# Moving small work into a Householder loop, reordering a refinement, and adding fill products before an aggregation

## The diff under test

The reciprocals of the row scales are taken two columns at a time within Householder steps 64 to 125; three columns are left for the end. The entries of E_rep are made before those of D_rep, with fewer waits. ScalarE makes the two halves of level_D. On TensorE the product that forms U comes before the one that spreads the eigenvalues; UT is formed in bank 6; in the second refinement the product of U with itself comes last of four. The sign chain works on whole signs, and UT is updated first and signed afterwards. Eight fill products instead of four stand before the transposition of UT, and three new ones after it.

```diff
@@ scalar
+            act.wait_ge(width_set, 1)
+            act.activation(level_D[:, 0, :], D_rep[:, :], ACT.Copy, scale=es[:, 15:16]).then_inc(diagonal_set, 1)
+            act.activation(level_D[:, 1, :], D_rep[:, ::-1], ACT.Copy, scale=es[:, 15:16]).then_inc(diagonal_set, 1)
             act.wait_ge(levels_set, 1)
@@ tensor
+            pe.wait_ge(vt_ready, 1)
+            pe.matmul(bank[4][:, 0:N], QT[:, :], VT[:, :], start=True, stop=True).then_inc(e_ten, 1)
             pe.wait_ge(lam_in, 1)
             pe.matmul(bank[7][:, 0:N], ones[:, :], deg_row[:, :], start=True, stop=True).then_inc(lam_out, 1)
-            pe.wait_ge(vt_ready, 1)
-            pe.matmul(bank[4][:, 0:N], QT[:, :], VT[:, :], start=True, stop=True).then_inc(e_ten, 1)
-            pe.matmul(bank[5][:, 0:N], VT[:, :], QT[:, :], start=True, stop=True).then_inc(e_ten, 1)
+            pe.matmul(bank[6][:, 0:N], VT[:, :], QT[:, :], start=True, stop=True).then_inc(e_ten, 1)
             for r in range(REFINE):
...
                 pe.matmul(bank[4][:, 0:N], lap[:, :], U[:, :], start=True, stop=True).then_inc(rf_AU, 1)
-                pe.matmul(bank[3][:, 0:N], U[:, :], U[:, :], start=True, stop=True).then_inc(rf_S, 1)
                 if last:
                     pe.matmul(bank[1][:, 0:N], U[:, :], BQ[:, 1, :], start=True, stop=True).then_inc(basis_done, 1)
+                else:
+                    pe.matmul(bank[3][:, 0:N], U[:, :], U[:, :], start=True, stop=True).then_inc(rf_S, 1)
                 pe.wait_ge(rf_in, 3 * r + 2)
                 pe.matmul(bank[5][:, 0:N], U[:, :], AU[:, :], start=True, stop=True).then_inc(rf_C, 1)
+                if last:
+                    pe.matmul(bank[3][:, 0:N], U[:, :], U[:, :], start=True, stop=True).then_inc(rf_S, 1)
...
-            keep_clock(4, 3)
+            keep_clock(8, 3)
             pe.wait_ge(vec_signed, 1)
             pe.transpose(bank[4][:, 0:N], UT[:, :], ident[:, :]).then_inc(e_ten, 1)
+            keep_clock(3, 3)
             pe.wait_ge(eig_done, 1)
@@ vector, in the Householder loop
                 at_signs = own(v.scalar_tensor_tensor(flipped, tail[:, :], NONE, at_most, ALU.is_le, ALU.not_equal))
+                if k >= H:
+                    done = slice(2 * (k - H), 2 * (k - H) + 2)
+                    own(v.reciprocal(gam_rep[:, done], inv_gam[:, done]))
                 v.wait_ge(norm_done, k + 1)
@@ vector, after it
-            step(v.reciprocal(gam_rep[:, 0:N - 1], inv_gam[:, 0:N - 1]))
+            ROWS_LEFT = 2 * (NSTEP - H)
+            step(v.reciprocal(gam_rep[:, ROWS_LEFT:N - 1], inv_gam[:, ROWS_LEFT:N - 1]))
+            groups = NSTEP // RESCALE * RESCALE
+            by_group = lambda a: a.rearrange("p (g r) -> p g r", r=RESCALE)
+            v.tensor_tensor(E_rep[:, NSTEP:N - 1], gam_rep[:, NSTEP:N - 1], xrow[NSTEP % 2][:, N - 1:N], ALU.mult)
+            v.tensor_tensor(E_rep[:, groups:NSTEP], inv_gam[:, groups + 1:NSTEP + 1], gam_rep[:, groups:NSTEP], ALU.mult)
+            v.tensor_tensor(by_group(E_rep[:, 0:groups])[:, :, 0:RESCALE - 1], by_group(inv_gam[:, 1:groups + 1])[:, :, 0:RESCALE - 1],
+                            by_group(gam_rep[:, 0:groups])[:, :, 0:RESCALE - 1], ALU.mult)
+            step(v.tensor_copy(E_rep[:, RESCALE - 1:NSTEP:RESCALE], inv_gam[:, RESCALE:N - 1:RESCALE]))
+            step(v.scalar_tensor_tensor(sizes[:, 1:N + 1], E_rep[:, :], -1.0, E_rep[:, :], ALU.mult, ALU.max))
             for i in range(2):
                 v.tensor_tensor(D_rep[:, i:N - 1:2], xrow[i][:, i:N - 1:2], gam_rep[:, i:N - 1:2], ALU.mult)
-            v.tensor_tensor(E_rep[:, NSTEP:N - 1], gam_rep[:, NSTEP:N - 1], xrow[NSTEP % 2][:, N - 1:N], ALU.mult)
-            step(v.tensor_tensor(E_rep[:, 0:NSTEP], inv_gam[:, 1:N - 1], gam_rep[:, 0:NSTEP], ALU.mult))
-            step(v.tensor_copy(E_rep[:, RESCALE - 1:NSTEP:RESCALE], inv_gam[:, RESCALE:N - 1:RESCALE]))
             v.wait_ge(qt_done, 1)
-            step(v.tensor_copy(D_rep[:, N - 1:N], bank[4][:, 0:1]))
-            v.sem_inc(qt_read, 1)
-
-            step(v.scalar_tensor_tensor(sizes[:, 1:N + 1], E_rep[:, :], -1.0, E_rep[:, :], ALU.mult, ALU.max))
+            v.tensor_copy(D_rep[:, N - 1:N], bank[4][:, 0:1]).then_inc(qt_read, 1)
...
+            v.tensor_scalar(es[:, 15:16], by_width, WIDTH, None, ALU.mult).then_inc(width_set, 1)
...
-            v.tensor_scalar(level_D[:, 0, :], D_rep[:, :], by_width, WIDTH, ALU.mult, ALU.mult)
...
-            v.tensor_scalar(level_D[:, 1, :], D_rep[:, ::-1], by_width, WIDTH, ALU.mult, ALU.mult)
...
+            v.wait_ge(diagonal_set, 2)
             link = sweep(((12,), (4, 5, 11), (4, 5, 11, 12), (7, 8, 9, 10, 11, 12, 13, 14)))
@@ vector, second refinement (the loop is written out) and signs, their new order
+            v.wait_ge(rf_AU, 2)
+            link.need(at_Ulam)
+            v.tensor_tensor(AU[:, :], bank[4][:, 0:N], zdn[:, :], ALU.subtract).then_inc(rf_in, 1)
+            norm_aggr(0, 1)
+            norm_eps(0, 1)
+            v.wait_ge(basis_copied, 1)
+            link(v.tensor_tensor(sums, zt[:, CUT:N:CUT], sgn_E, ALU.mult))
+            at_sums = link.mark(v.tensor_tensor(sums, sums, zt[:, CUT - 1:N - 1:CUT], ALU.add))
+            v.wait_ge(rf_S, 2)
+            link.need(at_UT)
+            v.scalar_tensor_tensor(gam[:, :], bank[3][:, 0:N], -0.5, half_ident[:, :], ALU.mult, ALU.add).then_inc(rf_gamma, 1)
+
+            v.wait_ge(rf_C, 2)
+            at_E = link.mark(v.tensor_tensor(E[:, :], bank[5][:, 0:N], rec[:, :], ALU.mult))
...
+            v.tensor_tensor(E[:, :], E[:, :], zup[:, :], ALU.mult).then_inc(rf_in, 1)
+            at_torn = link.mark(v.tensor_tensor(torn, torn, torn, ALU.mult))
+            link.need(at_quarters)
+            at_signs = link.mark(v.tensor_scalar(signs, signs, -2.0, None, ALU.mult))
...
-            at_sign = link.mark(v.tensor_scalar(sign, half_sgn_v[:, 0:1], -2.0, None, ALU.mult))
-            link.need(at_UT)
-            link.need(at_sign)
-            at_signed = link.mark(v.tensor_scalar(zdn[:, :], UT[:, :], sign, None, ALU.mult))
+            at_side = link.mark(v.copy_predicated(signs[:, 0:1], right_half, signs[:, 4:5]))
             norm_shift(0, 1)
-            v.wait_ge(rf_EU, REFINE)
-            link.need(at_signed)
-            v.scalar_tensor_tensor(UT[:, :], bank[6][:, 0:N], sign, zdn[:, :], ALU.mult, ALU.add).then_inc(vec_signed, 1)
+            v.wait_ge(rf_EU, 2)
+            v.tensor_tensor(UT[:, :], UT[:, :], bank[6][:, 0:N], ALU.add)
+            link.need(at_side)
+            link(v.copy_predicated(signs[:, 0:1], cut_holds[:, 1:2], signs[:, 3:4]))
+            v.tensor_scalar(UT[:, :], UT[:, :], signs[:, 0:1], None, ALU.mult).then_inc(vec_signed, 1)
```

More of the change, by code:

```diff
@@ L177, in build @@
         levels_set, levels_spread = sem("levels_set"), sem("levels_spread")
+        width_set, diagonal_set = sem("width_set"), sem("diagonal_set")
         cmp_ready, cmp_summed, cmp_read = sem("cmp_ready"), sem("cmp_summed"), sem("cmp_read")
@@ L878, in _ @@
             by_width = es[:, 17:18]
+            v.tensor_scalar(es[:, 15:16], by_width, WIDTH, None, ALU.mult).then_inc(width_set, 1)
             v.tensor_scalar(es[:, 14:15], es[:, 2:3], 1.0 / WIDTH, None, ALU.mult)
-            v.tensor_scalar(es[:, 15:16], by_width, WIDTH, None, ALU.mult)
             v.tensor_scalar(E_rep[:, :], E_rep[:, :], by_width, WIDTH, ALU.mult, ALU.mult)
-            v.tensor_scalar(level_D[:, 0, :], D_rep[:, :], by_width, WIDTH, ALU.mult, ALU.mult)
             step(v.tensor_scalar(es[:, 0:1], es[:, 0:1], -1e-5, by_width, ALU.add, ALU.mult))
             v.tensor_tensor(NE2[:, :], E_rep[:, :], E_rep[:, :], ALU.mult)
-            v.tensor_scalar(level_D[:, 1, :], D_rep[:, ::-1], by_width, WIDTH, ALU.mult, ALU.mult)
             step(v.tensor_scalar(es[:, 0:1], es[:, 0:1], WIDTH, -FIRST_STEP, ALU.mult, ALU.add))
@@ L1273, in _ @@
             couplings = E_rep[:, CUT - 1:N - 1:CUT]
-            sgn_E, sums, half_sgn_v, quarters, halves, torn, least_torn, sign = (
-                sg[:, i:j] for i, j in ((0, 7), (7, 14), (14, 21), (21, 25), (25, 27), (27, 30), (30, 31), (31, 32)))
+            sgn_E, sums, signs, quarters, halves, torn, least_torn = (
+                sg[:, i:j] for i, j in ((0, 7), (7, 14), (14, 21), (21, 25), (25, 27), (27, 30), (30, 31)))
             right_quarter, right_half, cut_holds = (chosen[:, i:j] for i, j in ((0, 2), (2, 3), (3, 6)))
@@ L1308, in _ @@
             norm_aggr(0, 0)
[L1310 to L1370, removed]
@@ new lines, in _ @@
+            v.wait_ge(rf_in, 1)
+            at_Ulam = link.mark(v.tensor_tensor(zdn[:, :], U[:, :], lam_row, ALU.mult))
+            link.need(at_differences)
+            link.mark(v.reciprocal(rec[:, 0:H], rec[:, 0:H]))
+            v.wait_ge(rf_AU, 1)
+            link.need(at_Ulam)
+            v.tensor_tensor(AU[:, :], bank[4][:, 0:N], zdn[:, :], ALU.subtract).then_inc(rf_in, 1)
+            v.wait_ge(e_ten, 7)
```

(74 more changed lines are left out.)

## The program it belongs to

```python
x = layernorm(x + gcn_lstm(x, adj, ...))          # two graph convolutions, LSTM windows of 1 to 4
# spectral layer
L_norm = d_inv_sqrt[:, None] * (diag(deg) - A) * d_inv_sqrt[None, :]
_, U = jnp.linalg.eigh(L_norm)                     # 128 x 128
agg = jnp.einsum('mn,bnd->bmd', U.T, features)
h = jax.nn.relu(agg @ W1 + b1)
x = layernorm(x + jnp.einsum('nm,bmd->bnd', U, h @ W2 + b2))
x = layernorm(x + split_adjacency_conv(x, ...))
x = layernorm(x + causal_attention(x, ...))
```

## Where the time went without the edit

| what | value |
|---|---|
| time, median of 3 runs | 468.15 us (468.01 to 468.34) |
| profiled execution | 468.24 us, span of its slowest core 466.4 us (cores 463.8 to 466.4) |
| busy share of VectorE, TensorE, ScalarE, GpSimd | 89%, 53%, 35%, 20% |
| end of the Householder loop, slowest core | about 288.5 us |
| start of the first aggregation, slowest core | 417.24 us |
| granted TensorE clock, slowest core, 411 to 412.5 us | 0.50 |
| the same, 413 to 416 us | 1.00 |
| the same, 416.5 to 423 us | 0.50 |
| the same, 423 to 424 us | 0.91 |

### Profiler output for the unedited kernel

The page is one execution under the profiler, slowest core; times in us unless marked ns, Lnnn a source line. Parts: engine busy times, 40 slices in busy tenths (PEclk is TensorE's granted clock), DMA queues, the critical chain, the costliest instruction groups (busy, mean ns, idle before and its releaser), DMA issues.

```text
span 466.4 us, 6415 instructions; the slowest of 8 cores (463.8 to 466.4 us)
## 1 busy us (share of the span) xinstructions
PE 244.9 (53%) x980; PEld 191.7 (41%) x980; DVE 417.1 (89%) x3254; ACT 162.4 (35%) x735; POOL 92.1 (20%) x167
## 2 busy tenths in 40 slices
PE   3355555565534344443333333686885850479883
PEld 1233333444423233332222222275774750367873
DVE  5999999999999999999999999998899999963466
ACT  2334344344344334323233322544352410034333
POOL 5222222222222222322222221000000000112301
PEclk9999999999999999999999999977788875568997
DMA  6500000000000000000000000000000000000001
GB/s 163 142 3 0 1 2 1 1 0 1 1 1 1 1 1 1 1 1 1 2 1 1 1 1 1 0 1 1 0 1 1 1 1 0 1 1 0 2 0 45
DMA packets 5149, 4.48 MB, mean 10 GB/s; under 512 B 466, under 2 KB 4084, under 8 KB 5108
## 3 DMA queue, kind: packets, MB, share of 16 engines
q1 hardware_dynamic: 5108, 4.08, 3.2%
HBM read 3.56 MB, written 0.52 MB: 9 GB/s over the span
## 4 chain that ended last, share of the span: by engine, by line
DVE 66%; PE 14%; POOL 11%; issue 5%; ACT 4%; POOLq 0%; DVEq 0%; ACTq 0%
POOL norm L437 10%; DVE xrow L853 6%; DVE hc L829 6%; DVE junk_v L846 5%; DVE hc L844 4%; DVE BQ L787 4%; PE bank L588 3%; DVE hc L838 3%; ACT junk_a L296 3%; DVE BQ L791 2%; PE bank L654 2%; DVE terms L1032 2%; DVE zt L815 2%; DVE upd L850 2%; DVE cmpb L1055 2%
## 5 line engine op out<-in xcount | busy, mean ns | idle before, releaser
L555 PE MATMUL bank<-BQ,prod 128*128 128x127 f32 (+62 forms) x252 | 87.0, 442 | 154.5 <-DVE zt L815 154.5
L555 PEld LDWEIGHTS bank<-BQ,prod 128*128 128x128 f32 x252 | 63.2, 311 | 182.9 <-DVE zt L815 181.8
L437 POOL TENSOR_TENSOR norm<-sumsq,half_col 128x1 f32<-128x1 f32 x126 | 72.7, 577 | 206.9 <-ACT junk_a L296 112.1
L298 ACT ACTIVATE junk_t<-xrow 128x126 f32<-128x126 f32 (+62 forms) x126 | 31.2, 247 | 79.3 <-DVE xrow L853 79.2
L588 PE MATMUL bank<-hid,WihT 128*128 128x128 f32 (+3 forms) x144 | 44.8, 475 | 10.7 <-DVE hid L928 9.0
L296 ACT ACTIVATE junk_a<-xrow 128x127 f32<-128x127 f32 (+62 forms) x63 | 17.8, 283 | 81.1 <-DVE xrow L853 80.0
L588 PEld LDWEIGHTS bank<-hid,WihT 128*128 128x128 f32 x144 | 32.9, 244 | 19.9 <-DVE hid L928 10.5
L329 ACT ACTIVATE gates<-bank,b_col 128x128 f32<-128x128 f32 (+3 forms) x72 | 27.4, 426 | 28.0 <-PE bank L595 21.9
L829 DVE SCALAR_TENSOR_TENSOR hc<-norm,hc,sumsq 128x1 f32<-128x1 f32 x126 | 27.7, 220 | 9.7 <-POOL norm L437 0.9
L791 DVE SCALAR_TENSOR_TENSOR BQ<-xrow,upd,BQ 128x127 f32<-128x127 f32 (+62 forms) x126 | 35.4, 281 | 0.0
L853 DVE SCALAR_TENSOR_TENSOR xrow<-xrow,hc,bank 128x127 f32<-128x127 f32 (+62 forms) x126 | 35.3, 280 | 0.0
(11 more groups left out here) (381 smaller groups left out, 677.0 us busy)
## 6 DMA issues: line engine op xcount, KB each, us to landing
xs<-in_x SPq DMA_DIRECT2D x2, 256.0 KB, 3.9
out<-wnat SPq DMA_DIRECT2D x4, 128.0 KB, 1.9
W_sb<-in_L_gnn_W SPq DMA_DIRECT2D x1, 192.0 KB, 3.1
Wqkv_sb<-in_L_gnn_Wqkv SPq DMA_DIRECT2D x1, 192.0 KB, 3.2
Wg_sb<-in_L_gnn_Wg SPq DMA_DIRECT2D x2, 64.0 KB
W_sb<-in_L_gnn_W SPq DMA_DIRECT2D x2, 64.0 KB, 2.9
adj_sb<-in_adj SPq DMA_DIRECT2D x1, 64.0 KB, 1.8
Wo_sb<-in_L_gnn_Wo SPq DMA_DIRECT2D x1, 64.0 KB, 2.9
```

Source lines behind the costliest of these rows:

```text
L298: act.activation(junk_t[:, q + 1:N], xrow[k % 2][:, q + 1:N], ACT.Square, accum_out=tail[:, :])
L437: pool.tensor_tensor(norm2[:, :], sumsq4[:, :], half_col[:, :], ALU.pow).then_inc(norm_done, 1)
L555: pe.matmul(bank_y[k % 2][:, q:N], prod[:, z:z + 1].broadcast_to([N, N]), BQ[:, 0, q:N], start=True, stop=True)\
```

## Forecast, written ahead of the run

VectorE was taken to bound the kernel until about 402 us, then single chains through TensorE and VectorE. The terms -1.3 + 0.2 + 0.6 - 0.5 - 1.4 = -2.4 us gave 465.8 us, range 464.2 to 467.6.

## On the chip

About level: a run takes 0.38% less time than it did.

| | before | changed |
|---|---|---|
| median of 6 runs | 467.91 us (467.76 to 468.34) | 466.38 us (465.93 to 466.60) |
| ratio, 95% interval | | 0.9962 (0.9952 to 0.9971) |
| spans of the cores, profiled execution | 463.8 to 466.4, mean 464.8 | 462.1 to 464.6, mean 463.5 |

The change makes the kernel faster by 0.38%, some 1.5 to 1.8 us. The profile after is that of core 1, its slowest.

The account below looks back on a forecast made before the run.

Parts of the forecast that it names:

- End of the loop: End of the Householder loop: shorter last reciprocal, fewer waits in the following chain and level_D on ScalarE, together -1.3 us.
- the 62 small reciprocals: Within the Householder loop: they fall where VectorE waits for GpSimd's norm; +0.2 us allowed for them.
- The product that forms U goes first: Before refinement: the eigenvalue product ends about 0.8 us later and VectorE reads it before copying U, +0.6 us.
- Refinement and signs: Refinement to the signed UT: last signing shorter and the other operations in the sign chain's gaps, -0.5 us.
- the other orders change little: In refinement: the other reorderings change little, as gam still stands ahead of E on VectorE; no size given.
- Fill products: Around UT's transposition: eight fills at 0.27 us and three more keep the clock high for aggregation and first linear layer, -1.4 us.
- The strongest way to the other side: At the fills: half clock, 0.43 us each, aggregation delayed 2.4 us, clock not raised in time, about 469.2 us; slower: 0.08.

## Looking back

### Why the prediction held in the time and missed in the fills

The time came out at 466.38 us; 465.8 was forecast, with a range of 464.2 to 467.6. The direction and the range held, but the gain was about two thirds of the one forecast, and its make-up was another: the fill products fell short by 1.0 us, and the end of the loop gave 0.4 us more than its share. That these two partly cancelled was luck.

**Main cause.** The gain comes from the end of the Householder loop. From there to the first sweep the mean over the cores fell from 6.42 to 4.92 us, and with this part alone on the kernel before, it was 4.92 as well and the kernel took 466.74 us against 468.23. The whole change took 466.38 against 467.91. All that was changed behind the eigenvectors nets nothing: from the scaling of the eigenvectors (zt) to the first residual of the spectral layer it takes 23.59 us before and 23.60 after.

**End of the loop.** Forecast was -1.3 us, with 0.2 us set aside for the 62 small reciprocals. It gave -1.50, and the reciprocals cost nothing visible: the loop ended at 288.44 before and 288.31 after, and the two operations around such a reciprocal start 0.27 us apart, against 0.25 without it, as VectorE waits there for GpSimd's norm anyway. The placement was right; two terms were sized wrongly. The last reciprocal gave 0.78 us and the two level_D operations 0.39, as forecast; E_rep ahead of D_rep with fewer waits gave 0.33 instead of 0.2, and the 0.2 set aside was not needed. From the last reciprocal's start to the reciprocal of the width it took 4.08 us before and 2.97 after, from there to the first sweep 2.34 and 1.95.

**The product that forms U goes first.** Forecast was +0.6 us, because VectorE still reads the eigenvalue row before it copies U. That was right in kind and measured +0.84; with only this order put back in the changed kernel, U was ready 0.84 us sooner.

**Refinement and signs.** From U to the signed UT it took 0.40 us less, where -0.5 was forecast. The step that the other orders change little failed in part: with the product of U with itself put second again in the changed kernel, UT was signed another 0.36 us sooner, since gam waits for that product (0.50 us in the changed kernel, 0.14 with this put back) and E for gam's place on VectorE. How much of the 0.40 is the new order is uncertain by 0.36 us: with the Householder part alone the same instructions as before took 11.41 us instead of 11.05.

**Fill products.** This is the step that failed. It said that eight fills at 0.27 us reach just past the end of the signs, and that the faster aggregation leaves -1.4 us. (From 414.21 us eight at 0.27 end at 416.4 and not at 416.5; and 2.5 less 0.4 is 2.1, of which 0.7 were taken off for cores whose clocks switch at other times, without a row for it.) Two things in it were wrong. The first is the clock: the 0.27 us were read on a core whose clock was up, and there the price holds or is a little high (eight took 1.95 us with the fills alone on the kernel before). In the changed kernel no core had it up when the fills began: eight took 3.38 to 3.62 us. The second is the room: the fills were laid into the old trace, in which they start 2.09 us ahead of the end of the signed UT, while the same change's shorter way to the signed UT leaves 1.07. Even on cores at the upper level, the transposition started 0.45 us behind the signed UT in every run with the new signs and eight fills. Together the transposition started 2.23 us behind the signed UT, on the mean, instead of 0.06. The faster products gave back 2.6 us (3.58 to 1.79 for the aggregation, 5.68 to 4.87 for what follows), so -0.4 was left. The fast products themselves were forecast well: 2.5 us.

The change's parts work against one another. The fills alone on the kernel before shorten the stretch from the scaling of zt to the first residual to 21.28 us, by 2.3, and the kernel took 465.93 us against 468.23, no less a gain than the whole change's; seven of eight cores there are at 2.4 GHz before the fills start. In that kernel TensorE has its products from 6.05 to 9.72 us behind the scaling of zt without a gap, and the clock rises around their end. In the changed kernel the run starts later, from 6.89 to 10.46, and ends in a wait of 0.38 us for gam, and the clock does not rise until 15.8 to 17.5. Putting back the eigenvalue product ahead of the one that forms U, or the product of U with itself to second place, brought the clock up early on one core of eight each, both together on four. That the later start and the wait are the reason is not shown: with the Householder part alone, and TensorE's order untouched, three of eight cores stayed at the lower level too. In the changed kernel the old four fills are the better number, by 1.1 us of this stretch (22.49 against 23.60).

The Trainium skill says in "TensorE: Matmul & The Clock Gate", section "What's actually happening", that the throttled state is the default and that activity releases it. The trace agrees: on the slowest core of the changed kernel the clock was 0.50 from 404 to 413 us, with TensorE busy 7.60 of 9.00 us, and 0.98 from 418 to 424 us, after fills and transposition had kept it busy all of 413 to 417.

**The strongest way to the other side** was fills at the lower clock delaying the aggregation by 2.4 us without raising the clock in time, at 469.2 us. Its first half came true almost to the number (2.23 us), with the right price (0.43 us a fill, eight in 3.48 on the mean) but by luck in the rest. In the old trace eight at 0.43 us from 414.21 end at 417.65, 1.3 us behind the transposition's start at 416.39; on the one core at the lower level with the fills alone on the kernel before, eight such fills held it up by 1.38 us. The rest of the 2.23 comes from the smaller room. Its second half did not: the clock was up when the aggregation began, on every core. That half decided the sign, by estimate: the faster products' 2.6 us are more than the 1.5 that the whole change gained.

**Left open.** The sweeps and the LSTM took 106.61 to 107.78 us on the mean of the cores in the nine profiles, with 106.61 and 107.09 in two of the same kernel; their 0.36 us between before and changed is not put down to anything. Why the clock rises on four cores with the old order and the new signs, on five with the Householder part alone, and on seven in the kernel before, was not settled. The Householder part and the eleven fills with the old order and the old signs, which these numbers speak for, were not run; with TensorE's old order put back in the changed kernel, the three executions without a core at 0.81 took 464.76 to 465.67 us, 2.3 us or more below the 467.96 to 468.81 of the kernel before on that chip.

### What to carry to other kernels

Price a fill product at the clock that the engine will have when it starts, core by core, and not at the clock of one core in the old trace, and count the room for it with the rest of the change in place; ahead of a product that the critical path waits for, fills at half clock are a delay. Moving a run of products by under a microsecond went here with a lost clock on most cores, so measure a reordering together with the fills and each alone. When an engine reads two results in a fixed order, bringing forward the product of the second is a loss (0.84 us here). Work put where an engine waits for another each step, as the two-column reciprocals here, was free.

### What the runs showed of the hardware that was not expected

TensorE's granted clock has a third value, 0.81, neither of its two levels. It comes to pairs of neighbouring cores, in most of the profiles that have it at 421 to 423 us, within the spectral layer, and stays until 458 to 465; on one pair, with TensorE's old order put back, it stood already in stretches from 313 us on. How often it comes differs between chips: one execution of 21 of the kernel before had it on one chip, 22 of 25 on another. In the changed kernel on the latter, windows of core 0:

```profile
416.00:420.00 4.00, 4.00 (x24) 1.00 0.00 0
424.00:440.00 16.00, 15.22 (x113) 0.81 0.00 1
```

and of core 4 in the same execution:

```profile
416.00:420.00 4.00, 4.00 (x25) 1.00 0.00 0
424.00:440.00 16.00, 14.13 (x122) 1.00 0.00 1
```

The stretch from the first residual to the end took 42.51 to 42.56 us on cores 0 to 3 and 39.56 to 39.58 on cores 4 to 7: 3 us for the slowest core, twice what the whole change gained. Medians of the slowest core from chips that do this hide gains of this size; stretches of undisturbed cores do not.

The Trainium skill has a peak-current limiter at 13/16 of the clock, about 0.81, in "TensorE: Matmul & The Clock Gate", section "Seeing it yourself", and says that it takes a whole die. The value agrees with the 0.81 here. The reach does not: with the fills alone on the kernel before, cores 0 and 1 needed 42.65 and 42.53 us for that stretch while cores 2 and 3 of their die needed 39.90 and 39.83. The measurement decides.
